# An indirect DMA that adds the source rows to the edge terms in SBUF, in place of an identity product on TensorE

**Profile.** One profiled execution on the slowest core, in us unless ns is written; L12 is line 12 of the kernel. 1 busy time (PEld: TensorE's weight loads), 2 busy tenths in 40 slices (PEclk: granted clock), 3 DMA queues, 4 the chain that ended last, 5 costly groups with the idle time before them and its releaser, 6 DMA issues.

```text
span 1540.7 us, 31135 instructions
## 1 busy us (share of the span) xinstructions
PE 1283.8 (83%) x8093; PEld 1065.5 (69%) x8093; DVE 1026.4 (67%) x2311; ACT 631.4 (41%) x1245; POOL 1117.2 (73%) x1165
## 2 busy tenths in 40 slices
PE   4577777777776898888998998995999999999983
PEld 3455656555565677777777777774899999998872
DVE  6549887576764566565566655663666888878765
ACT  1334555555554565555555555562111111111111
POOL 4377777777777777777777777776777777777770
PEclk8889999999998999999999999997999999999995
DMA  3623333333335454454444444532887778778721
GB/s 108 166 75 93 93 94 92 92 88 92 91 93 106 111 136 123 126 132 134 124 124 133 131 124 126 141 87 80 255 258 229 220 222 242 224 224 243 221 68 38
DMA packets 198340, 214.15 MB, mean 139 GB/s; under 512 B 60426, under 2 KB 161805, under 8 KB 198227
## 3 DMA queue, kind: packets, MB, share of 16 engines
q1 hardware_dynamic: 147615, 131.62, 28.0%
q0 software_dynamic: 36352, 74.52, 20.5%
q10 hardware_dynamic: 14260, 6.68, 1.5%
HBM read 202.74 MB, written 9.85 MB: 138 GB/s over the span
## 4 chain that ended last, share of the span: by engine, by line
POOL 48%; PE 24%; issue 17%; DMA 5%; DVE 3%; DVEq 2%; SPq 1%; ACT 0%; POOLq 0%; ACTq 0%; PEldq 0%
POOL gath L842 48%; PE bank L1172 5%; PE bank L1159 5%; PE bank L1163 4%; PE bank L1318 3%; PE bank L1305 2%; DMA xt<-in_x 1%; DMA gath<-src_term,src_col 1%; DVEq L1839 1%; DMA xs<-in_x 1%; PE bank L1174 1%; PE bank L1148 1%; DMA dst_rows<-in_dst 1%; DMA gath<-layer_input,src_col 0%; SPq L745 0%
## 5 line engine op out<-in xcount | busy, mean ns | idle before, releaser
L842 POOL DMA_INDIRECT gath<-src_term,src_col x784 | 752.6, 960 | 269.7 <-issue 235.6
L842 POOL DMA_INDIRECT gath<-layer_input,src_col x336 | 330.4, 983 | 105.8 <-issue 101.2
L1163 PE MATMUL bank<-gath,ident 128*128 128x512 f32 x392 | 217.5, 638 | 107.2 <-DMA gath<-src_term,src_col 107.2
L1568 DVE TENSOR_TENSOR oh<-bank,dst_rel 128x1024 f32<-128x1024 f32 x140 | 170.7, 1219 | 172.6 <-PE bank L1174 172.6
L1159 PEld LDWEIGHTS bank<-terms_r,terms_l 128*128 128x128 f32 x1568 | 212.4, 203 | 65.8 <-issue 62.9
L1172 PEld LDWEIGHTS bank<-oh,msg 128*128 128x128 f32 x1568 | 208.9, 208 | 57.3 <-issue 42.6
L1833 DVE TENSOR_SCALAR_CACHE_REDUCE terms_l<-dst_bc,node_col 64x512 f32<-64x512 int32 x196 | 221.8, 1132 | 19.3 <-issue 9.3
L1159 PE MATMUL bank<-terms_r,terms_l 128*128 128x128 f32 x1568 | 221.3, 287 | 13.6 <-issue 7.8
L1172 PE MATMUL bank<-oh,msg 128*128 128x128 f32 x1568 | 211.8, 293 | 4.2 <-DVE v L1965 3.3
L1356 PE MATMUL bank<-S 128*128 128x288 f32 x672 | 170.0, 406 | 0.2 <-issue 0.2
L972 ACT ACTIVATE msg<-bank 128x512 f32<-128x512 f32 x196 | 113.7, 596 | 128.6 <-PE bank L1163 126.3
(11 more groups left out here) (200 smaller groups left out, 1751.7 us busy)
## 6 DMA issues: line engine op xcount, KB each, us to landing
dst_bc<-in_dst SPq DMA_DIRECT2D x195, 128.0 KB
xT<-sorted_src SPq DMA_DIRECT2D x42, 512.0 KB
xs<-layer_input SPq DMA_DIRECT2D x136, 128.0 KB
gath<-src_term,src_col POOLq DMA_INDIRECT x784
terms_l<-layer_input SPq DMA_DIRECT2D x88, 128.0 KB
terms_r<-layer_input SPq DMA_DIRECT2D x88, 128.0 KB
msg<-layer_input SPq DMA_DIRECT2D x80, 128.0 KB
ef_s<-in_edge_attr SPq DMA_DIRECT2D x97, 64.0 KB
```

The source lines that it names most:

```text
L842: g.indirect_dma_start(out=gath[:, slot, j * D:(j + 1) * D], out_offset=None, in_=table[0:rows, :], in_offset=bass.IndirectOffsetOnAxis(ap ...
L1163: mm(bank[h][:, :], ident[:, :], gath[:, slot, :], start=False, stop=True).then_inc(pre_ps, 1)
L1568: ve_.tensor_tensor(oh[:, u, :, :], iota_ps.unsqueeze(1).to_broadcast(shape), dst_rel[:, ds((k + first) * (2 * CH), 2 * CH)].unsqueeze(2). ...
```

**Timings so far.**

| what | us |
|---|---|
| time, median of 3 runs (lowest to highest) | 1538.16 (1537.1 to 1539.23) |
| the profiled execution, its own time | 1542.75 |
| its span | 1540.7 |
| PE busy in the span | 1283.8 (83%) |
| POOL (GpSimd) busy | 1117.2 (73%) |
| DVE (VectorE) busy | 1026.4 (67%) |
| ACT (ScalarE) busy | 631.4 (41%) |
| first to last start of the 784 source gathers | 57.1 to 1047.2 |
| idle time of POOL before its gathers ended by the identity product (10 times) | 3.1 |
| idle time of POOL before the first gather of the second layer | 3.63 |
| PE busy from 1073 to 1540 us, the second layer (467 us), at a granted clock of 0.95 | 428.30 |

**Computes.**

```python
def layer0(h, src, dst, edge_feat, W1, b1, W2, b2, W3, b3, W4, b4):
    msg_input = concatenate([h[src], h[dst], edge_feat], axis=-1)
    messages = silu(msg_input @ W1 + b1) @ W2 + b2
    agg = segment_sum(messages, dst, num_segments=6250)
    h_new = silu(concatenate([h, agg], axis=-1) @ W3 + b3) @ W4 + b4
    return h_new + h

def layer1(h, src, dst, eps, W1, b1, W2, b2, gamma, beta):
    z = (1 + eps) * h + segment_sum(h[src], dst, num_segments=6250)
    r = relu(z @ W1 + b1) @ W2 + b2 + h
    return relu(layernorm(r) * gamma + beta)

x = layernorm(x + layer0(x, ...))
x = layernorm(x + layer1(x, ...))
```

**Change tried.** ScalarE copies the bank with the target and edge terms into the group's ring slot (`keep_terms`). GpSimd waits for that copy, and its four indirect DMAs add the rows of the source table to what lies in the slot (`compute_op=ALU.add`). ScalarE then takes SiLU of the slot. The identity product and TensorE's wait for the gather are gone. The messages and what follows them come one step later, the node updates two steps later, and the banks that hold message sums are used with the parity that fits this.

```diff
+            def add_rows(slot, indices, gathered):
+                for j in range(CH):
+                    g.indirect_dma_start(
+                        out=gath[:, slot, j * D:(j + 1) * D], out_offset=None, in_=A_d[0:N, :],
+                        in_offset=bass.IndirectOffsetOnAxis(ap=indices[:, j:j + 1], axis=0),
+                        compute_op=ALU.add).then_inc(gathered, 16)
...
                 for g in (2 * k, 2 * k + 1):
-                    if g >= RING:
-                        pool.wait_ge(pre_ps, done(g - RING))
-                    gather_rows(A_d, N, g % RING, src_col[:, g * CH:(g + 1) * CH], gathered[g % RING])
+                    pool.wait_ge(terms_kept, done(g))
+                    add_rows(g % RING, src_col[:, g * CH:(g + 1) * CH], gathered[g % RING])
...
+            def keep_terms(k, m, q):
+                for h in range(2):
+                    g = 2 * k + h
+                    act.wait_ge(pre_ps, done(g))
+                    a.copy(gath[:, 2 * m + h, :], bank[h][:, :]).then_inc(terms_kept, 1)
+
             def messages(k, m, q):
                 u = m % 2
                 for h in range(2):
                     g = 2 * k + h
-                    act.wait_ge(pre_ps, done(g))
+                    act.wait_ge(gathered[2 * m + h], 16 * CH * (q + 1))
                     act.wait_ge(sums_ps, done(k - 2))
-                    a.activation(msg[:, 2 * u + h, :], bank[h][:, :], ACT.Silu).then_inc(msg_made, 1)
+                    a.activation(msg[:, 2 * u + h, :], gath[:, 2 * m + h, :], ACT.Silu).then_inc(msg_made, 1)
...
-            steps(act, NPAIR - 2, (), of_unit(8, hidden0), of_unit(10, store0), of_unit(11, start_T),
-                  of_pair(1, edge_features), of_pair(0, window_x), of_pair(2, messages),
-                  of_unit(9, lambda j: None if rsqrt_on_pool(j) else std0(j)), of_early(2, keep_early))
+            steps(act, NPAIR - 2, (), of_unit(10, hidden0), of_unit(12, store0), of_unit(13, start_T),
+                  of_pair(1, edge_features), of_pair(0, window_x), of_pair(2, keep_terms), of_pair(3, messages),
+                  of_unit(11, lambda j: None if rsqrt_on_pool(j) else std0(j)), of_early(2, keep_early))
...
-                    pe.wait_ge(msg_made, done(g - 2))
+                    pe.wait_ge(terms_kept, done(g - 2))
                     for j in range(CH):
-                        mm(bank[h][:, j * D:(j + 1) * D], terms_l[:, u, h, j, :], terms_r[:, u, h, j, :],
-                           start=j == 0, stop=False)
-                    slot = 2 * m + h
-                    pe.wait_ge(gathered[slot], 16 * CH * (q + 1))
-                    mm(bank[h][:, :], ident[:, :], gath[:, slot, :], start=False, stop=True).then_inc(pre_ps, 1)
+                        last = mm(bank[h][:, j * D:(j + 1) * D], terms_l[:, u, h, j, :], terms_r[:, u, h, j, :],
+                                  start=True, stop=True)
+                    last.then_inc(pre_ps, 1)
```

More of the change, by code:

```diff
@@ L316, in build @@
         pre_ps = counter("pre_ps", "pe")
+        terms_kept = counter("terms_kept", "act")
         msg_made = counter("msg_made", "act")
@@ L611, in in_banks @@
             return [of_unit_in(0, FIRST_BEFORE, lag, lambda j: body(j, bank[6])),
-                    of_unit_in(FIRST_BEFORE, UNITS - 1, lag, lambda j: body(j, bank[2])),
+                    of_unit_in(FIRST_BEFORE, UNITS - 1, lag, lambda j: body(j, bank[3])),
                     of_unit_in(UNITS - 1, UNITS, lag, lambda j: body(j, bank[0]))]
@@ L622, in build @@
         FIRST_EARLY = SORTED + 2
-        FIRST_BEFORE = (FIRST_EARLY + 3 - 8) // 2
+        FIRST_BEFORE = (FIRST_EARLY + 3 - 10) // 2
         TURNS = (21, 22, 24, 25, 28, 29, 31, 32, 35, 36, 40, 41)
@@ L794, in _ @@
             sp.wait_ge(consts, 1)
-            steps(sp, NPAIR - 2, (1, SORTED, SORTED + 1, SORTED + 2), of_unit(9, load_unit0), of_pair(0, load_pair),
+            steps(sp, NPAIR - 2, (1, SORTED, SORTED + 1, SORTED + 2), of_unit(11, load_unit0), of_pair(0, load_pair),
                   at_steps({1: load_weights, SORTED: store_chunks, SORTED + 1: load_bases,
@@ L861, in gather_bridge @@
                     g = 2 * k + h
-                    pool.wait_ge(pre_ps, done(g - RING))
+                    pool.wait_ge(msg_made, done(g - RING))
                     gather_rows(x1_d, EARLY_TILES * P, g % RING, bridge_rows[:, k - NPAIR, h * CH:(h + 1) * CH],
@@ L921, in _ @@
             pool.wait_ge(src_ready, 1)
-            skewed(NPAIR + BRIDGED, [(0, gather_sources), (9, rsqrt0_of)])
+            skewed(NPAIR + BRIDGED, [(0, gather_sources), (11, rsqrt0_of)])
             either_order(pool, ordered1, any_order)
@@ L1118, in sum_misfits @@
                 pe.wait_ge(misfits_made, 6)
-                pe.wait_ge(sums_added, done(SORTED - 4))
-                mm(bank[2 + SORTED % 2][0:1, XW:XW + 6], ones[:, 0:1], misfits[:, :],
+                pe.wait_ge(sums_added, done(SORTED - 5))
+                mm(bank[3 - SORTED % 2][0:1, XW:XW + 6], ones[:, 0:1], misfits[:, :],
                    start=True, stop=True).then_inc(misfits_summed, 1)
@@ L1198, in ordered_out0 @@
             def ordered_out0(j, ps):
-                pe.wait_ge(sums_added, done(min(2 * j + 4, NPAIR - 1) if isinstance(j, int) else 2 * j + 4))
+                pe.wait_ge(sums_added, done(min(2 * j + 5, NPAIR - 1) if isinstance(j, int) else 2 * j + 5))
                 out0(j, ps)
@@ L1213, in sort_bank @@
             def sort_bank(s):
-                pe.wait_ge(sums_added, done(s - 4))
-                return bank[2 + s % 2]
+                pe.wait_ge(sums_added, done(s - 5))
+                return bank[3 - s % 2]
             def keys_to_columns(s, h, run):
@@ L1437, in _ @@
                   of_early(3, early_kept), of_pair(1, turn_ef), of_pair(2, pre_sums), (0, NPAIR, keys_taken),
-                  of_unit_in(FIRST_BEFORE, UNITS - 1, 9, hnew_read), of_pair(3, message_sums),
+                  of_unit_in(FIRST_BEFORE, UNITS - 1, 11, hnew_read), of_pair(4, message_sums),
                   at_steps({4: weight_products}), of_early(2, early_rows), of_early(3, early_sums),
-                  of_unit(10, ordered_turn_x1), *in_banks(8, ordered_out0), of_unit(7, ordered_hidden0),
+                  of_unit(12, ordered_turn_x1), *in_banks(10, ordered_out0), of_unit(9, ordered_hidden0),
                   (0, NPAIR, turn_keys))
@@ L1685, in take_columns @@
                 ve_.tensor_copy(key_cols.rearrange("p (r c) -> p c r", c=CH)[:, 2 * h:2 * h + 2, :],
-                                bank[2 + s % 2][:, XW:XW + 2 * ROWS].rearrange("p (c r) -> p c r", c=2)) \
+                                bank[3 - s % 2][:, XW:XW + 2 * ROWS].rearrange("p (c r) -> p c r", c=2)) \
                     .then_inc(keys_read, 1)
@@ L1693, in take_rows @@
                 dve.wait_ge(keys_turned, n)
-                ve_.tensor_scalar(key_rows[:, h * XW:(h + 1) * XW], bank[2 + s % 2][0:ROWS, XW:2 * XW],
+                ve_.tensor_scalar(key_rows[:, h * XW:(h + 1) * XW], bank[3 - s % 2][0:ROWS, XW:2 * XW],
                                   sign[:, b:b + 1], None, ALU.mult).then_inc(keys_read, 1)
@@ L1720, in take_chunks @@
                 dve.wait_ge(keys_turned, n)
-                ve_.tensor_copy(src_chunks[:, h * XW:(h + 1) * XW], bank[2 + s % 2][:, XW:2 * XW]) \
+                ve_.tensor_copy(src_chunks[:, h * XW:(h + 1) * XW], bank[3 - s % 2][:, XW:2 * XW]) \
                     .then_inc(keys_read, 1)
@@ L1746, in count_misfits @@
                 dve.wait_ge(misfits_summed, 1)
-                ve_.tensor_reduce(misfit_sum[:, :], bank[2 + SORTED % 2][0:1, XW:XW + 6], AX_X, ALU.add) \
+                ve_.tensor_reduce(misfit_sum[:, :], bank[3 - SORTED % 2][0:1, XW:XW + 6], AX_X, ALU.add) \
                     .then_inc(misfits_added, 1)
@@ L2075, in any_order @@
                 all_units1(dve, rows1, norm1, norm2)
-            steps(dve, NPAIR - 2, range(2, SORTED + 2), at_steps({5: weight_products}), *in_banks(9, rows0),
-                  of_pair(1, windows), of_pair(1, one_hots(0, sums_ps, oh_made)),
-                  of_pair(3, add_sums), of_unit(9, ordered_norm0), (0, NPAIR, sort_edges),
+            steps(dve, NPAIR - 2, range(2, SORTED + 2), at_steps({5: weight_products}), *in_banks(11, rows0),
+                  of_pair(1, windows), of_pair(2, one_hots(0, sums_ps, oh_made)),
+                  of_pair(4, add_sums), of_unit(11, ordered_norm0), (0, NPAIR, sort_edges),
                   of_early(4, add_early), of_early(1, early_hots))
```

**After the run.** The edit cost 31.3% of the run time.

| | before | after |
|---|---|---|
| time, median (lowest to highest), us | 1538.14 (1537.08 to 1541.33), 8 runs | 2020.94 (2018.99 to 2022.07), 8 runs |
| span of the profiled execution, us | 1540.7 | 2018.2 |
| mean duration of a source gather on GpSimd, us | 0.960 | 1.555 |
| idle time of GpSimd ahead of the source gathers, us | 269.7 | 280.6 |
| packets of GpSimd's DMA queue | 36352 | 124160 |

The change makes the kernel slower: ratio 1.3134, 95% interval 1.3119 to 1.3148, or 482.8 us.

What follows compares the result with a forecast made beforehand. GpSimd, with its 784 gathers, was taken to bound the first layer. 1538 us plus 10 for the later start and 10 of stalls gave 1558 us, between 1545 and 1605.

Steps and rivals of the forecast that it cites:

- The step that failed: GpSimd's 784 source gathers in the first layer: an adding DMA was held likelier to cost the same 0.96 us.
- the bad case: GpSimd's source gathers: if the adding DMA costs GpSimd 0.05 us more each, that is 39 us.
- The start: First gather on GpSimd: waits for ScalarE's first copied terms, starts near 67.3 in place of 57.1, 10 us lost.
- The loop: ScalarE's terms copies and GpSimd's gathers: ScalarE needs 8.3 of 8.7 us left, so stalls of 10 us together.
- TensorE's saving: Identity products in the first layer: 217.5 us leave TensorE, which GpSimd does not wait for, giving nearly nothing.
- The way to a faster kernel that was given 4%: Second layer: TensorE's clock 1.0 in place of 0.95 gives back 21 us, ending at 1527 us; chance 4%.

**Why the prediction was wrong.**

**What was forecast.** 1558 us, slower by 20: 10 us for a later start, 10 us of stalls in a new loop between ScalarE and GpSimd, and nothing for the DMAs themselves. It came out 483 us slower. The direction was right, and so was the engine that sets the pace: GpSimd's 784 indirect DMAs give the first layer its length. The price of one of them was wrong.

**The step that failed.** The prediction held it likelier that an indirect DMA that adds costs GpSimd the same 0.96 us as one that writes, and allowed 39 us (0.05 us on each) as the bad case. It costs 1.555 us. 0.595 us more on 784 issues is 466 us, and GpSimd has no slack to hide any of it: the span from the first to the last of these issues grew by 465.9 us. This is the main cause, and two runs from opposite sides show it. The changed kernel with its DMAs made plain again, all else kept, took 1575.16 us in place of 2020.94, with the issue at 0.957 us, so 446 of the 483 us are the adding form's. The old kernel with adding DMAs, its order, ring and identity product kept, took 2014.15 us in place of 1538.8, with the issue at 1.554 us.

**What the extra is.** It is time in which GpSimd itself is busy. It depends little on the number of rows: in the changed kernel with its DMAs cut to fewer rows, one for each partition, the adding form took 1546, 1454, 1422, 1340 and 1300 ns with 128, 96, 64, 32 and 16 partitions, the plain one 952, 940 and 902 ns with 128, 64 and 32. So, by an estimate from these, some 0.39 us of it comes with the form and some 1.6 ns with each row. It hardly depends on bytes (1534 ns at half the width) and not on what is queued: a plain one of 64 rows right behind an adding one takes its 940 ns all the same. What GpSimd does in that time no trace shows. The Trainium skill ("DMA: Bandwidth & Descriptors", section "SWDGE vs HWDGE vs iDMA") says that descriptors of DMAs issued from GpSimd are computed there by software. A time on GpSimd that grows with the rows fits that, though no run here shows the descriptors. What the traces show is packets: the queue carried 144 for an adding DMA of 128 rows and 32 for a plain one, with equal bytes. They are not the price. The totals of the runs with fewer rows fit 32 packets for an adding DMA of 16 rows, as many as a plain one has, and it still took 1300 ns, where the plain one of 128 rows took 952.

**The start.** Forecast: the first gather must wait for the first copied terms, and starts near 67.3 in place of 57.1 us, and nothing later gives that back. Measured: 67.27, and the stretch from the last gather's start to the end is 494.9 us long, before 493.5. This term was right, if with some luck to the tenth: with the DMAs made plain the same wait ended at 70.92.

**The loop.** Forecast: while ScalarE gets from the landing of one pair to the next terms copy, GpSimd has one pair queued, 10.1 us, and ScalarE needs 8.3 of the 8.7 us left, hence about 10 us of stalls. In the changed kernel there were none: ten waits for the copy, 3.1 us together, are no longer than the 0.3 us between any two issues. A pair of slower issues lasts 8 times 1.86 = 14.9 us, and ScalarE is in time. With the DMAs made plain, at the pace the estimate was made for, GpSimd waited about 21.6 us beyond its usual issue time: the size was off by a factor of two, and the path was another. Some 17.8 us of it came from ScalarE's place in its own list, which the estimate had not counted: ten times it stood 4 to 5.5 us at a node update whose turned tile TensorE had not delivered, with the terms copy behind it. The other 3.8 us were one gather that landed late.

**TensorE's saving.** Forecast: 217.5 us of identity products come off an engine that GpSimd doesn't wait for, and give nearly nothing. That was right: with the products gone and the DMAs made plain the kernel was still 36 us slower than before. In the changed kernel TensorE's busy time in the gather phase even rose, 817 to 826 us, as the clock that it was granted there fell from 0.93 to 0.73. The way to a faster kernel that was given 4%, a clock of 1.0 in the second layer, didn't come: TensorE was granted 0.96 there, before 0.95, and the stretch behind the gathers kept its length.

**What to carry to other kernels.**

Where an engine runs without a gap, the price of each of its instructions is the kernel's time, and a new form of such an instruction (here the same DMA with an addition) should be measured by itself before anything is built round it: 0.6 us more on one issue is easily overlooked, and on 784 of them it was 466 us. Taking work off TensorE at the cost of GpSimd's time can pay only where TensorE is the one that others wait for, and here it was not. Where a loop must have ScalarE in time, count what stands ahead in its program order with its waits, not only its own work.

**What the runs showed of the hardware.**

- The adding indirect DMA landed little later than the plain one. From the end of a group's last issue to the start of the instruction that waited for it, the median was 1.84 us in the changed kernel (151 waits of SiLU) and 1.67 us with its DMAs made plain (116 waits of SiLU); the identity product of the kernel before also had 1.67 us (56 waits). So the 0.6 us lie in the issue; the landing adds some 0.2 us more, and GpSimd doesn't wait for it.
- The two forms cut the same transfer differently: 74.52 MB of GpSimd's queue went in 36352 packets with plain DMAs and in 124160 with adding ones. The plain kernel's 1136 gathers have 32 packets each. The 16 bridge and 336 later gathers, plain in both kernels, are then 11264 packets, so an adding one of 128 rows has (124160 - 11264)/784 = 144. In the runs with fewer partitions the totals are 89664 and 55168, which less the 11264 are 400 and 224 for a group of four; n + 16 packets for an adding DMA of n rows and 32 for a plain one of any size give just that. Each DMA's own packets were not counted.
- In the changed kernel TensorE's mean granted clock during the source gathers was 0.73, with 0.93 before and, by stage, 0.76 to 0.89 in the changed kernel with plain DMAs. It was busy 826 of 1458 us there, before 817 of 991, and stood idle 290.7 us ahead of the message sums, before 4.2. A matmul of the edge terms took a mean of 360 ns in place of 287.
- The first adding DMA of the changed kernel took 1.76 us and the second 1.58, the third and those after it mostly 1.55 (median 1.552).
